# Three bank pairs in the embedding, sums by chunks, and expert weights picked block by block

### What is the reference?

```python
h = conv(x, pe_w, stride 4) + pe_b                    # patch embedding
t = layernorm(h over 64 channels) * pe_ng + pe_nb
for i in (0, 1): t = swin_block(t, ...)
h = concat([cls_tok, t]);  h = h + mixer(layernorm(h))
x = layernorm(h)                                      # the norm "cn1"
logits = mean(x over tokens) @ Wr + br                # the router, per image
rw = softmax(softmax(logits) * scale(loads));  top_w, top_i = top_k(rw, 2)
y = sum over the 2 experts e: top_w[e] * (gelu(x @ W1[e] + b1[e]) @ W2[e] + b2[e])
h = h + layernorm(y + x) * gamma + beta               # the norm "cn2"
```

### What was edited?

- Embedding: three bank pairs (`k % 3`); variance k is issued ahead of convolution k+2; the variance is four 64x64 products in place of two of 128x128, with the halves swapped for f = 1; the gain is three VectorE instructions in place of one, two of them across the partition halves; the bias products go into unused columns of two of the banks, ahead of convolutions 4 and 5.
- Norms: the chunk loop is unrolled. The norm before the router also sums each chunk, one chunk behind.
- Router and experts: weights are picked for w = 0 only before the first step; those for w = 1 between the output steps, four picks a step. The copies of the input by GpSimd are gone (TensorE reads `X3`), and the expert steps are unrolled.

```diff
-        ps = [pb(f"pe_ps{i}", [P, 2, 512]) for i in range(2)]
+        ps = [pb(f"pe_ps{i}", [P, 2, 512]) for i in range(3)]
-        ps_b = pb("pe_bias", [P, 512])
+        BEFORE = (4, 5)
+        ps_b = [ps[k % 3][:, 0, CH:512] for k in BEFORE]
...
-                    wait(pe, gained, k - 1)
+                    wait(pe, gained, k - 2)
...
                     for f in range(2):
-                        last = nc.tensor.matmul(ps_var[:, f, 0:CH], con("mean_ones"), sq[k % 2][:, f, :], start=True, stop=True)
+                        for g in range(2):
+                            r, at = slice(C * g, C * g + C), C * (g ^ f)
+                            last = nc.tensor.matmul(ps_var[at:at + C, f, 0:CH], con("mean_ones")[r, r], sq[k % 2][r, f, :], start=True, stop=True)
...
                 conv(0)
+                conv(1)
                 for k in range(UNITS):
-                    if k + 1 < UNITS:
-                        conv(k + 1)
-                    else:
-                        biases()
                     variance(k)
+                    if k + 2 < UNITS:
+                        wait(pe, gained, k)
+                        if k + 2 in BEFORE:
+                            biases(BEFORE.index(k + 2))
+                        conv(k + 2)
                 projected_biases()
...
-                    nc.vector.scalar_tensor_tensor(xg[k % 2][:], ps[k % 2][:, :, 0:CH], con("pg"), rstd[k % 2][:], ALU.mult, ALU.mult).then_inc(gained, 1)
+                    gain = lambda own, f, root: nc.vector.scalar_tensor_tensor(xg[k % 2][own, f, :], ps[k % 3][own, f, 0:CH], con("pg")[root, :], rstd[k % 2][root, f, :], ALU.mult, ALU.mult)
+                    gain(slice(0, P), 0, slice(0, P))
+                    gain(slice(0, C), 1, slice(C, P))
+                    gain(slice(C, P), 1, slice(0, C)).then_inc(gained, 1)
+                    if k in BEFORE:
+                        fold_biases(BEFORE.index(k))
...
 def chunks(eng, step, last):
-    paired(eng, lambda k, q, turn: step(k, q), 0, last, 5, 12, 4)
+    for k in range(last + 1):
+        step(k, k % 4)
...
-                link(nc.vector.reduce_sum(sums[:, 0:1], X3[:, 0:TIME], AX.X))
-                dve.wait_ge(summed, 1)
-                link(nc.vector.tensor_tensor(sums[:], sums[:], X3[:, CLS:COLS], ALU.add))
+                link(nc.vector.reduce_sum(sums[:], partial[:], AX.X))
...
-                    for i, (w, c) in enumerate(((0, 0), (0, 1), (1, 0), (1, 1))):
-                        dst, own = w1_sel[:, i * FF:(i + 1) * FF], ew1[:, e * FF:(e + 1) * FF]
+                    for c in range(2):
+                        dst, own = w1_sel[:, c * FF:(c + 1) * FF], ew1[:, e * FF:(e + 1) * FF]
...
-                for e in range(N_EXP):
-                    for i in range(8):
-                        g, w, c = i // 4, i // 2 % 2, i % 2
...
+                for e in range(N_EXP):
+                    pick_down(0, e)
+                picks = [(pick, 1, e) for pick in (pick_up, pick_down) for e in range(N_EXP)]
+                for k, (w, at, n) in enumerate(STEPS):
                     dve.wait_ge(y_ps, k + 1)
...
+                    for pick, of, e in picks[4 * k:4 * k + 4]:
+                        pick(of, e)
...
     def ffn_in(dve, k, q, at, n, centred, rstd, done, inner, stored):
         nc.vector.tensor_tensor(X3[:, ds(at, n)], centred[:, 0:n], rstd[:, 0:n], ALU.mult).then_inc(done, 1)
+        if k:
+            w, i = divmod(k - 1, PER)
+            dve.wait_ge(done, k)
+            nc.vector.reduce_sum(sums[:, w, i:i + 1], X3[:, (k - 1) * CH:k * CH], AX.X)
+        if k == NCH:
+            dve.wait_ge(done, k + 1)
+            nc.vector.tensor_copy(sums[:, :, PER], X3[:, CLS:COLS])
```

More of the change, by code:

```diff
@@ L77, in wait @@
     eng.wait_ge(sem, value)
[L80 to L91, removed]
 def load_ln_exp(nc):
@@ L212, in embed @@
         rstd_ready, gained, placed = sem("pe_rstd_ready"), sem("gained"), sem("placed")
+        assert BEFORE[1] + 1 < UNITS <= BEFORE[0] + 3
         bias_ps, bias_made, folds, made = sem("bias_ps"), sem("bias_made"), sem("folds"), sem("table_made")
@@ L255, in conv @@
                             rows = slice(32 * r, 32 * r + KP)
-                            last = nc.tensor.matmul(ps[k % 2][C * g:C * g + C, f, 0:CH], pw_c[rows, :], pat[rows, k * CH:(k + 1) * CH], start=True, stop=True)
+                            last = nc.tensor.matmul(ps[k % 3][C * g:C * g + C, f, 0:CH], pw_c[rows, :], pat[rows, k * CH:(k + 1) * CH], start=True, stop=True)
                     last.then_inc(conv_ps, 1)
@@ L264, in variance, with biases @@
                     for f in range(2):
-                        last = nc.tensor.matmul(ps_var[:, f, 0:CH], con("mean_ones"), sq[k % 2][:, f, :], start=True, stop=True)
+                        for g in range(2):
+                            r, at = slice(C * g, C * g + C), C * (g ^ f)
+                            last = nc.tensor.matmul(ps_var[at:at + C, f, 0:CH], con("mean_ones")[r, r], sq[k % 2][r, f, :], start=True, stop=True)
                     last.then_inc(var_ps, 1)
[L268 to L275, removed]
+                def biases(b):
+                    pe.wait_ge(weights_in[b], 16)
+                    for i, name in enumerate(("qP", "kP", "vBD")):
+                        nc.tensor.matmul(ps_b[b][:, i:i + 1], wt(b, name), wt(b, "n1b"), start=True, stop=True)
+                    for i in range(2):
+                        last = nc.tensor.matmul(ps_b[b][:, 4 + i:5 + i], wt(b, "w1T")[0:C, i * P:(i + 1) * P], wt(b, "n2b")[0:C, :], start=True, stop=True)
@@ L276, in biases @@
                     last.then_inc(bias_ps, 1)
                 def projected_biases():
-                    pe.wait_ge(bias_made, 1)
                     for b in range(2):
-                        last = nc.tensor.matmul(ps_b[:, 8 * b + 3:8 * b + 4], wt(b, "pBD"), folded[b].vb[:], start=True, stop=True)
+                        pe.wait_ge(bias_made, b + 1)
+                        last = nc.tensor.matmul(ps_b[b][:, 3:4], wt(b, "pBD"), folded[b].vb[:], start=True, stop=True)
                     last.then_inc(bias_ps, 1)
@@ L300, in square @@
                     wait(act, var_ps, k - 1)
-                    nc.scalar.activation(sq[k % 2][:], ps[k % 2][:, :, 0:CH], ACT.Square).then_inc(squared, 1)
+                    nc.scalar.activation(sq[k % 2][:], ps[k % 3][:, :, 0:CH], ACT.Square).then_inc(squared, 1)
                 square(0)
@@ L325, in _, with fold_biases @@
                 dve.wait_ge(common_there, 16)
[L327 to L336, removed]
+                def fold_biases(b):
+                    dve.wait_ge(bias_ps, b + 1)
+                    f = folded[b]
+                    col = lambda i: ps_b[b][:, i:i + 1]
+                    nc.vector.tensor_scalar(f.qb[:], col(0), wt(b, "qbP"), SCALE, ALU.add, ALU.mult)
+                    nc.vector.tensor_scalar(f.kb[:], col(1), wt(b, "kbP"), None, ALU.add)
+                    nc.vector.tensor_tensor(f.b1[:], ps_b[b][:, 4:6], wt(b, "b1"), ALU.add)
+                    nc.vector.tensor_scalar(f.vb[:], col(2), wt(b, "vb"), None, ALU.add).then_inc(bias_made, 1)
@@ L338, in _ @@
                 image = X[:, 0:CLS].rearrange("p (f t) -> p f t", f=2)
                 for k in range(UNITS):
-                    if k == UNITS - 1:
-                        fold_biases()
                     dve.wait_ge(rstd_ready, k + 1)
-                    nc.vector.scalar_tensor_tensor(xg[k % 2][:], ps[k % 2][:, :, 0:CH], con("pg"), rstd[k % 2][:], ALU.mult, ALU.mult).then_inc(gained, 1)
+                    gain = lambda own, f, root: nc.vector.scalar_tensor_tensor(xg[k % 2][own, f, :], ps[k % 3][own, f, 0:CH], con("pg")[root, :], rstd[k % 2][root, f, :], ALU.mult, ALU.mult)
@@ L344, in _ @@
+                    gain(slice(0, P), 0, slice(0, P))
[3 more added lines that the diff above has]
+                        fold_biases(BEFORE.index(k))
                     dve.wait_ge(gained, k + 1)
                     nc.vector.tensor_scalar(image[:, :, k * CH:(k + 1) * CH], xg[k % 2][:], con("pbeta"), None, ALU.add).then_inc(placed, 1)
-                dve.wait_ge(bias_ps, 2)
+                dve.wait_ge(bias_ps, 3)
@@ L347, in _ @@
                 for b in range(2):
-                    nc.vector.tensor_scalar(folded[b].pb[:], ps_b[:, 8 * b + 3:8 * b + 4], wt(b, "pb"), None, ALU.add)
+                    nc.vector.tensor_scalar(folded[b].pb[:], ps_b[b][:, 3:4], wt(b, "pb"), None, ALU.add)
             @block.gpsimd
@@ L1320, in _, with router @@
                     leave(j)
-def router(nc, X3, scratch, tw, ew1, w1_sel, b1_sel, b2_mix, spread):
+def router(nc, partial, tw, ew1, hot, w1_sel, b1_sel, b2_mix, spread):
     with ExitStack() as ctx:
@@ L1335, in router @@
         load, scale = sb("load", [P, E]), sb("scale", [P, E])
-        cand, hot = sb("cand", [P, 2, E]), sb("hot", [P, 2, 2, E])
+        cand = sb("cand", [P, 2, E])
```

(121 more changed lines are left out.)

### What did one profiled run look like?

One profiled execution on the slowest core, in us unless ns is written; L12 is line 12 of the kernel. 1 busy time (PEld: TensorE's weight loads), 2 busy tenths in 40 slices (PEclk: granted clock), 3 DMA queues, 4 the chain that ended last, 5 costly groups with the idle time before them and its releaser, 6 DMA issues. The chain is left out here.

```text
span 1016.8 us, 32039 instructions
## 1 busy us (share of the span) xinstructions
PE 858.1 (84%) x13070; PEld 514.8 (51%) x13070; DVE 587.2 (58%) x1131; ACT 696.0 (68%) x1432; POOL 501.2 (49%) x564
## 2 busy tenths in 40 slices
PE   4678999999999889699999999996986687824996
PEld 1145766666667633377667666774332233311332
DVE  1225666666667511366676666673126899577238
ACT  3347788888887676678888888876655665742667
POOL 4006777667767400477677667771912467101100
PEclk8658999999999989899999999998999998866999
DMA  3000000000000000000000000001000000000003
GB/s 93 0 1 3 3 3 3 3 3 4 3 4 3 3 1 1 2 3 4 3 3 4 3 4 3 4 3 48 5 0 1 0 1 1 0 0 1 0 10 118
DMA packets 4085, 8.87 MB, mean 9 GB/s; under 512 B 834, under 2 KB 3112, under 8 KB 3944
## 3 DMA queue, kind: packets, MB, share of 16 engines
q1 hardware_dynamic: 3944, 6.86, 2.1%
HBM read 3.65 MB, written 3.21 MB: 7 GB/s over the span
## 5 line engine op out<-in xcount | busy, mean ns | idle before, releaser
L750 POOL TENSOR_TENSOR at_prob<-at_prob,at_mx 98x784 f32<-98x784 f32 x128 | 192.3, 1502 | 150.2 <-DVE at_mx L679 150.2
L674 DVE TENSOR_TENSOR at_prob<-at_ps_s,table 98x784 f32<-98x784 f32 x128 | 124.7, 975 | 146.6 <-PE at_ps_s L463 146.6
L594 ACT ACTIVATE at_probT<-at_ps_t 98x784 f32<-98x784 f32 x128 | 105.0, 820 | 79.1 <-PE at_ps_t L494 79.1
L679 DVE TENSOR_REDUCE at_mx<-at_prob 98x16 f32<-98x784 f32 x128 | 124.2, 970 | 4.4
L494 PE MATMUL at_ps_t<-common,at_prob 98*98 98x98 f32 x1024 | 112.7, 253 | 16.2 <-ACT at_prob L589 16.2
L463 PE MATMUL at_ps_s<-k_bd,q_bd 64*98 64x196 f32 x1024 | 118.8, 351 | 2.9 <-POOL k_bd L738 2.2
L589 ACT ACTIVATE at_prob<-at_prob 98x784 f32<-98x784 f32 x128 | 109.8, 858 | 8.8 <-POOL at_prob L750 7.1
L738 POOL TENSOR_TENSOR k_bd<-at_k_sb,common 128x392 f32<-128x392 f32 x128 | 109.1, 852 | 0.0
L494 PEld LDWEIGHTS at_ps_t<-common,at_prob 98*98 98x98 f32 x1024 | 87.0, 127 | 25.6 <-ACT at_prob L589 20.2
L744 POOL TENSOR_SCALAR X<-X,folded_pb 128x392 f32<-128x392 f32 (+2 forms) x34 | 40.9, 1206 | 114.7 <-PE at_ps_t L536 114.7
L617 ACT ACTIVATE at_rstd<-at_lnv 64x196 f32<-64x196 f32 x256 | 92.8, 362 | 2.4
(11 more groups left out here) (208 smaller groups left out, 1527.6 us busy)
## 6 DMA issues: line engine op xcount, KB each, us to landing
out<-res SPq DMA_DIRECT2D x14, 224.0 KB, 2.0
block_w<-in_blocks SPq DMA_DIRECT2D x2, 453.5 KB, 4.6
pat<-in_patches SPq DMA_DIRECT2D x12, 56.0 KB, 3.2
ew<-in_ew SPq DMA_DIRECT2D x1, 512.0 KB, 4.1
tail_w<-in_tail_w SPq DMA_DIRECT2D x1, 475.5 KB, 3.1
table<-in_biases SPq DMA_DIRECT2D x2, 150.1 KB
ew<-in_ew SPq DMA_DIRECT2D x1, 256.0 KB, 4.2
common<-in_common SPq DMA_DIRECT2D x1, 236.0 KB, 2.8
```

What stands on the lines that cost most here:

```text
L594: nc.scalar.activation(probT[s % 2][:].rearrange("p (h x) q -> p h (x q)", h=2), ps_t[0:PAIR, :, 0:4 * PAIR], ACT.Copy).then_inc(t_ready, 1)
L674: nc.vector.tensor_tensor(prob[s % 2][:], ps_s[0:PAIR, :, SCORES].rearrange("p h (f x) -> p h f x", f=2), own, ALU.add).then_inc(biased, 1)
L679: nc.vector.reduce_max(mx[s % 2][:], prob[s % 2][:].rearrange("p h f (j k) -> p (h f j) k", k=TOK), AX.X).then_inc(max_ready, 1)
L750: nc.gpsimd.tensor_tensor(scored, scored, mx[s % 2][:].unsqueeze(2).to_broadcast([PAIR, 2 * NH, TOK]), ALU.subtract).then_inc(shifted, 1)
```

### What were the times without the change?

| | us |
|---|---|
| median of 3 runs | 1018.49 (1018.35 to 1018.73) |
| the profiled execution, its own time | 1018.62 |
| its span in the trace | 1016.8 |
| busy: PE / DVE / ACT / POOL | 858.1 / 587.2 / 696.0 / 501.2 |
| granted TensorE clock, mean of the span | 0.926 |

### Did it help?

The edit saved 3.5% of the run time.

The changed kernel takes 984.45 us (981.44 to 985.05, 4 runs), the kernel before on the same chip 1018.61 us. The ratio is 0.9654, with a 95% interval of 0.9629 to 0.9678: faster by about 35 us. The profiled execution took 984.61 us, its span 982.8 us.

What follows compares the result with a forecast made beforehand. In the embedding and before the experts, the other engines were taken to wait mostly for one chain. The terms 25 + 1 + 4 + 7 - 1 gave 36 us off, so 982 us, range 973 to 992.

Steps and rivals of the forecast that it cites:

- For the embedding 25 us: Embedding: the serial unit of 8.4 us, seven units, becomes a pipeline; 25 us off, 19 to 30.
- The sum: Whole kernel: 25 for the embedding, 1 for the reductions, 4 and 7 for picks, less 1 for delayed steps: 36 us off.
- the variance as four 64x64 quadrants of 1.77 us: Embedding: the variance in quadrants should take about the convolution's 1.77 us, against 3.36 before.
- the price of the gain in pieces: Embedding: the gain in three pieces was estimated at 1.95 us instead of 1.15.
- A unit of 4 us: Embedding: remaining chain about 8 us for two units, so 4 us each, nearer 3.2 if TensorE speeds up.
- The sums of the tokens: Router to norm: 3.42 us of reduction leaves, 14 short reductions of about 0.5 us enter; net 1 us off.
- Picking half the weights later: Before the experts: half the 7.43 us up and 11.81 us down picks leave the path, about 4 and 7 us.
- The 1 us feared from picks between the steps: Expert steps: postponed picks run where VectorE has slack but may delay a step or two, about 1 us back.
- The strongest way to slower: Unit stays at 8.4 us, added reductions and picks stall norm and experts by over 13 us: near 1021 us; slower 0.02.

### Why was the prediction right?

**What made the kernel faster.** The main cause is the embedding's new order: a third bank pair, with the variance issued ahead of the convolution two units on and the bias products moved forward (these three were not tested apart). The unit of 8.4 us, in which convolution, variance, logarithm, exponential and gain followed one another, became a pipeline. Beside the same changed norm, router and experts, this order alone, with the old wide variance and the old gain, took the kernel from 1004.8 to 975.9 us (ratios to the kernel before 0.9853 and 0.9563), and the start of the first attention from 64.6 to 37.9 us; part of that came with TensorE's clock, which rose at about 13 us and stayed up. With the variance in four 64x64 products (the quadrants) on both sides, where TensorE's convolutions took 1.77 us throughout, the order moved the attention's start from 63.1 to 43.7 us and the kernel from 1003.6 to 984.45 us. The tail (norm, router and experts) gave the other 15.0 us: with only it changed the ratio was 0.9853. The quadrants took some of it back: without them and with the gain in one piece the ratio was 0.9563, with them 0.9654, about 9 us. Of this 5.8 us stand in the embedding (attention at 37.9 and 43.7 us); in the two traced executions another 2.0 lie in later stages, which the quadrants do not touch.

**Total and embedding.** Forecast were 982 us in a range of 973 to 992; 984.45 were measured. For the embedding 25 us were forecast. Its own stretch lost 23.7 us, and the new embedding alone made the kernel 20.4 us faster, as the two attentions behind it took 3.8 us longer in its traced execution. The sum came out because misses cancelled: it was to give 36 us, and the two profiled executions differ by 34.0, of which the embedding made 1.3 less than forecast, the tail 14.8 in place of 11, and stages that the sum left out cost 4.5.

**The step that did not hold: the variance as four 64x64 quadrants of 1.77 us, counted as a gain.** The duration was right (1.77 us), and the price of the gain in pieces was in the sum (1.95 us forecast, 2.08 measured, 1.15 before). What was not in it is that two 128x128 products in their place cost no more: with them the convolution fell from 1.77 to 0.98 us at about 13 us, and the whole variance took 1.74 us. With the quadrants TensorE stayed at 1.2 GHz, the convolutions 1.77 us to the end of the embedding. When one 128x128 product was added to each unit of quadrants, whose result nothing used, convolutions and quadrants both went to 0.98 us for part of the embedding; seven more products made it 2.6 us longer, and the total stayed the same within its noise (ratio 0.9653, interval 0.9599 to 0.9708). Wide products with the gain in three pieces came to 0.9606, half way between 0.9563 and 0.9654. That would give the pieces and the quadrants' low clock about half each, but the split is not shown: the intervals of neighbours overlap, and in that kernel the clock did not rise at 13 us, when no piece of a gain had run yet, but at 19.

**A unit of 4 us was forecast, nearer 3.2 if TensorE speeds up because it waits less.** It did wait less, busy 10.00 of the 10 us from 25 to 35, and did not speed up. Units took 3.4 to 4.5 us, and 5.7 with bias products ahead of them. With the wide products it did speed up, and the two units there without bias products took 3.5 and 2.6 us. The Trainium skill, "TensorE: Matmul & The Clock Gate", Part 1, says that the slow state is the default and that activity releases it. The trace agrees with the first half (the first convolutions take 1.77 us in every kernel here); 10.00 of 10 us busy did not do it in this stretch.

**Tail.** The sums of the tokens, moved from the router into the norm's chunks, were forecast at 1 us net and gave 1.4: the router's next step comes 3.45 us sooner, and the norm became 2.0 us longer. Picking half the weights later was forecast at 4 us for the up weights and 7 for the down weights: 4.1 us fewer stand in the router and 7.6 us fewer between the experts' start and the first down product. The 1 us feared from picks between the steps did not come: down products start 3.36 us apart beside them, as without. From the first down product to the end the kernel even won 1.7 us, of which 1.5 are that product: it took 1.72 us instead of 3.26, and TensorE, idle for 7.7 us ahead of it before, was not idle there.

**What the sum left out.** The lead after the embedding, 23.7 us, was 19.2 at the norm: in untouched code the first attention with its MLP took 1.4 us longer and the mixer 3.1. Over all eight kernels, one traced execution each, the mixer took 109.3 to 109.5 us in six, with the granted clock of its first units at 1.00, and 112.4 to 112.5 in two, with 0.83 there. No single part of the change goes with the longer one, but second attention and mixer together were 2.0 to 3.2 us longer in every kernel with some of the change than in the kernel before (455.8 us). Whether this is spread between executions or a cost of the change is not shown.

The strongest way to slower, a unit that stays at 8.4 us while sums and picks stall norm and experts, did not occur: even with the old order the quadrants brought the unit to 7.7 us, and only the norm became longer, by 2.0 us.

### What carries over to other kernels?

First break the serial chain, then look at the links: here the order alone won 29 us, 26.7 of them in the embedding, and the variance in quadrants on top of it lost 5.8 in the embedding and about 9 in the total. A product cut into quadrants is priced with what follows from it, the instructions that must undo its layout and the clock at which TensorE then runs; test each such part by itself, since a good total hid this loss. Work that serves only the second half belongs behind the first half's start: the postponed picks cost nothing that could be seen.

### What was not expected of the hardware?

In the changed kernel TensorE stayed at 1.2 GHz through some 30 us of convolutions of 17 rows, 64x64 products and bias products that stood nearly end to end (27.4 us busy of the 29.6 from 8.9 to 38.5 us). Adding 128x128 products of no use was followed by a higher clock for a time (1.77 to 0.98 us for the same convolution). The eight traces agree: the five kernels with 128x128 variance products have products in the embedding that ran shorter than at 1.2 GHz, the three with quadrants alone have none. More than this is not shown. The clock also fell with wide products in every unit, and in the changed kernel it rose at about 62 us, in the first attention, where no product since the embedding had been 128x128:

```profile
58.51 0.93 PE L535 MATMUL at_ps_n<-at_sq,common 64*64 64x196 f32 x8
...
70.57 0.56 PE L535 MATMUL at_ps_n<-at_sq,common 64*64 64x196 f32 x8
```

The clock column could not be read early in the trace. In the changed kernel it shows 1.00 from 25 to 35 us, where the convolution takes 1.77 us; in the kernel with the extra products the same window shows 0.50 for the same 1.77 us, and the next one 0.98 for quadrants of 0.98 us. The length of one and the same instruction told the level. The Trainium skill, "TensorE: Matmul & The Clock Gate", Part 1, warns that clock events in a trace can be unreliable; this trace agrees.

A gain across the partition halves costs VectorE little: three pieces take 2.08 us with two of them across, 1.97 with none. It is the cutting that costs, as one instruction for the same elements took 1.15 us. The two pieces on half the partitions make it 1344 columns in place of 896; from 1.15 us for 896 columns and 0.66 for 448, an estimate gives about 0.5 of the 0.8 us to the columns and 0.3 to the two more instructions.
